# Regrouping the products of a software-pipelined slot by their column width

**Profile.** One profiled execution on the slowest core, in us unless ns is written; L12 is line 12 of the kernel. 1 busy time (PEld: TensorE's weight loads), 2 busy tenths in 40 slices (PEclk: granted clock), 3 DMA queues, 4 the chain that ended last, 5 costly groups with the idle time before them and its releaser, 6 DMA issues.

```text
span 3789.3 us, 224561 instructions
## 1 busy us (share of the span) xinstructions
PE 3617.0 (95%) x88978; PEld 3037.5 (80%) x88978; DVE 2458.5 (65%) x10716; ACT 1460.8 (39%) x5317; POOL 1362.4 (36%) x3151
## 2 busy tenths in 40 slices
PE   6789999999999999999999999999999999988987
PEld 5678888888888888888888888888888885444444
DVE  8777777777777777777777777777777772111111
ACT  8633333333333333333333333333333332333332
POOL 6424444444444444444444444444444441000000
PEclk8899999999999999999999999999999999999999
DMA  5200000000000000000000000000000001121112
GB/s 172 54 8 12 11 12 11 11 11 11 11 12 11 11 11 11 12 11 11 11 11 11 12 11 11 11 11 11 12 11 11 11 8 37 53 75 53 53 51 61
DMA packets 219010, 90.06 MB, mean 24 GB/s; under 512 B 139952, under 2 KB 205904, under 8 KB 218704
## 3 DMA queue, kind: packets, MB, share of 16 engines
q1 hardware_dynamic: 218832, 87.28, 8.9%
HBM read 53.70 MB, written 33.55 MB: 23 GB/s over the span
## 4 chain that ended last, share of the span: by engine, by line
PE 52%; DVE 14%; issue 13%; POOL 12%; ACT 5%; POOLq 2%; DVEq 1%; ACTq 1%; DMA 0%; SPq 0%
PE bank L877 13%; PE bank L954 6%; PE bank L865 6%; PE bank L1034 6%; PE bank L947 5%; PE bank L1018 5%; PE bank L898 3%; ACT Y L574 3%; POOL CI L423 2%; DVE ACC L688 2%; POOL R L472 2%; POOL R L453 2%; PE bank L1042 2%; PE bank L922 1%; PE bank L931 1%
## 5 line engine op out<-in xcount | busy, mean ns | idle before, releaser
L877 PE MATMUL bank<-WHH,H 128*32 128x128 f32 x32768 | 1097.9, 275 | 34.4 <-DVE H L656 34.3
L877 PEld LDWEIGHTS bank<-WHH,H 128*32 128x32 f32 x32768 | 857.0, 110 | 137.2 <-DVE H L656 88.1
L865 PE MATMUL bank<-WIH,INP 128*32 128x128 f32 x16384 | 635.8, 273 | 1.5 <-DVE INP L705 1.5
L688 DVE SCALAR_TENSOR_TENSOR ACC<-bank,GR,ACC 128x128 f32<-128x128 f32 x1792 | 512.8, 332 | 0.8 <-ACT ACC L528 0.3
L865 PEld LDWEIGHTS bank<-WIH,INP 128*32 128x32 f32 x16384 | 468.9, 110 | 1.9 <-DVE INP L705 1.8
L1034 PEld LDWEIGHTS bank<-Y,VT 128*32 128x32 f32 x8192 | 162.3, 108 | 318.5 <-ACT Y L574 309.3
L545 ACT ACTIVATE EX<-MX 128x1 f32<-128x1 f32 x256 | 75.4, 295 | 832.7 <-DVE MX L737 832.7
L521 ACT ACTIVATE HTOK<-bank 128x128 f32<-128x128 f32 x1024 | 279.4, 273 | 260.6 <-PE bank L877 258.9
L787 DVE TENSOR_SCALAR bank<-INP,SH 128x512 f32<-128x512 f32 x66 | 49.6, 753 | 505.8 <-ACT Y L574 505.8
L574 ACT ACTIVATE Y<-bank 128x32 f32<-128x32 f32 x1024 | 202.6, 198 | 416.9 <-PE bank L1034 416.9
L1042 PE MATMUL bank<-INP 128*32 128x512 bf16 (+1 forms) x4096 | 350.4, 344 | 3.0 <-issue 3.0
(11 more groups left out here) (157 smaller groups left out, 7184.4 us busy)
## 6 DMA issues: line engine op xcount, KB each, us to landing
CI<-in_x SPq DMA_DIRECT2D x64, 256.0 KB, 2.6
XR<-in_x SPq DMA_DIRECT2D x32, 512.0 KB, 4.7
lt_rows<-LC SPq DMA_DIRECT2D x256, 64.0 KB, 1.6
XR<-lt_rows SPq DMA_DIRECT2D x32, 512.0 KB, 4.0
out<-X SPq DMA_DIRECT2D x8, 2048.0 KB, 10.0
WHH<-in_w_hhT SPq DMA_DIRECT2D x1, 1024.0 KB
X<-in_conv_w SPq DMA_DIRECT2D x1, 576.0 KB
WIH<-in_w_ihT SPq DMA_DIRECT2D x1, 512.0 KB
```

Source lines behind the costliest of these rows:

```text
L688: ins = nc.vector.scalar_tensor_tensor(acc[:, :], src, GR[:, e:e + 1], acc[:, :], ALU.mult, ALU.add)
L865: mm(pre[B * j:B * j + B, 0:128].rearrange("p (k i) -> p k i", k=KH), INP[:, par, k, t * B:(t + 1) * B], of_group(WIH[:, k, :], j), start= ...
L877: last = mm(bPRE[t % 2][B * j:B * j + B, 0:128].rearrange("p (k i) -> p k i", k=KH), H[:, ph, k, pt, :], of_group(WHH[:, k, :], j), start= ...
```

**Starting point.**

| What | Value |
|---|---|
| Time, median of 3 runs | 3791.55 us (3790.15 to 3794.19) |
| The profiled execution | 3791.35 us |
| Its span in the profile | 3789.3 us |
| Mean granted TensorE clock | 0.99 of full speed |
| Busy: TensorE products (PE) | 3617.0 us, 95% |
| Busy: TensorE weight loads (PEld) | 3037.5 us, 80% |
| Busy: VectorE (DVE) | 2458.5 us, 65% |
| Busy: ScalarE (ACT) | 1460.8 us, 39% |
| Busy: GpSimd (POOL) | 1362.4 us, 36% |

**Task.**

```python
# layer 0: batch-normed tokens, a tanhshrink projection, a tanh recurrence over 1024 positions
x = x + L0_conv(_ln_c(x))          # inp = tanhshrink(seq @ w_in.T + b_in)
                                   # h = tanh(inp @ w_ih.T + b_ih + b_hh + h @ w_hh.T); out = h @ w_out.T + b_out
t = to_tokens(x)
t = t + L0_ffn(_ln_t(t))           # 8 experts of 128x128, the best 2 by a router, weighted sum with expert biases
x = from_tokens(t)
# layer 1: a recurrence over 32 rows, and one over 1024 positions
x = x + L1_conv(_ln_c(x))          # out = relu(conv1d_9taps(x_row + out_of_row_above) + bias)
t = to_tokens(x)
t = t + L1_ffn(_ln_t(t))           # Wx batch-normed; y = sigmoid(wx_t + y @ V.T)
x = from_tokens(t)
```

**Patch.** On TensorE the product of the last-part weights (wx), the experts' biases (into bT) and the input products of the next slot's step 0 now stand behind step 2; T1, the taps, the experts and the transposes all stand behind step 3; the product with WOUT is split, three quarters behind step 0 and the last quarter behind step 1. On VectorE the experts are summed one by one into a single ACC2, spread between the other operations, and the biases are added at the end from PSUM; the copy of the biases on ScalarE is gone. State 3 is transposed behind the statistics of the router's tokens, and its tanh on ScalarE goes ahead of the convolution's eviction and the exponential. On GpSimd the gather for the next slot goes behind TC's split, and the sum T3C is made in two halves.

```diff
...
                     pool.wait_ge(conv_ps, q >> 1)
                     wait_first(pool, y_ready, q >> 1, pool_waits)
                     operands(q >> 1, b0, row, 0)
-                if "z" in nxt:
-                    wait_first(pool, z_ps, i, pool_waits)
-                    gather(i + 1, 1 - s)
                 if "ln" in on:
                     wait_first(pool, mv3_ready, l + 1, pool_waits)
                     nc.gpsimd.tensor_scalar(V3[:, :], MV3[:, 1:2], EPS_T, None, ALU.add).then_inc(pv3, 1)
...
                     nc.gpsimd.tensor_copy(TCH[:, :], TC[:, :]).then_inc(tch_ready, 1)
                     pool.wait_ge(tch_ready, o + 1)
                     nc.gpsimd.tensor_tensor(TCL[:, :], TC[:, :], TCH[:, :], ALU.subtract).then_inc(tcl_ready, 1)
+                if "z" in nxt:
+                    wait_first(pool, z_ps, i, pool_waits)
+                    gather(i + 1, 1 - s)
                 if "put" in on:
                     wait_first(pool, mv2_ready, n + 1, pool_waits)
                     nc.gpsimd.tensor_scalar(V2[:, :], MV2[:, 1:2], EPS_C, None, ALU.add).then_inc(pv2, 1)
...
                     wait_first(pool, t4_ps, q - 1, pool_waits)
                     here = X[:, bass.ds(b0, 2 * IMGS), bass.ds(row * WW, WW)]
                     t3 = T3C[:, :].rearrange("p (b w) -> p b w", w=WW)
-                    nc.gpsimd.tensor_tensor(t3, here, Y[:, bass.ds(b0, 2 * IMGS), :], ALU.add).then_inc(t3c_ready, 1)
-                    wait_first(pool, t3c_ready, (q >> 1) + 1, pool_waits)
+                    for k in range(2):
+                        nc.gpsimd.tensor_tensor(t3[:, k * IMGS:(k + 1) * IMGS, :],
+                                                X[:, bass.ds(b0 + k * IMGS, IMGS), bass.ds(row * WW, WW)],
+                                                Y[:, bass.ds(b0 + k * IMGS, IMGS), :], ALU.add).then_inc(t3c_ready, 1)
+                    wait_first(pool, t3c_ready, q + 1, pool_waits)
                     nc.gpsimd.tensor_copy(here, t3).then_inc(x3_ready, 1)
 
             run(slot)(pool)
...
                         act.wait_ge(tanh_done, STEPS * g + t + 1)
                         bias(t)
                 step(0)
-                if "put" in on:
-                    act.wait_ge(acc_ps, n + 1)
-                    act.wait_ge(t23_ps, n)
-                    nc.scalar.copy(ACC[:, :], bT[:, 0:C]).then_inc(acc_sb, 1)
                 step(1)
                 if "z" in on:
                     act.wait_ge(z_ps, i + 1)
...
                                                     bias=ZB[:, k:k + 1])
                     last.then_inc(th_ready, 1)
                 step(2)
+                step(3)
                 if "conv" in on and (s + LAG["conv"]) % 2 == 1:
                     act.wait_ge(conv_ps, (q >> 1) + 1)
                     nc.scalar.activation(Y[:, bass.ds(((q >> 1) & (PER_ROW // 2 - 1)) * 2 * IMGS, 2 * IMGS), :],
...
                 if "moe" in on:
                     act.wait_ge(mx_ready, o + 1)
                     nc.scalar.activation(EX[:, :], MX[:, 0:1], ACT.Exp, scale=-1.0, bias=MX[:, 1:2]).then_inc(e_ready, 1)
-                step(3)
                 if "put" in on:
                     act.wait_ge(t23_ps, n + 1)
                     nc.scalar.copy(X[:, :, bass.ds((n & (GROUPS - 1)) * STEPS, STEPS)].rearrange("p b s -> p s b"),
...
                         nc.vector.transpose(H[:, 1 - s, :, t, :], HTOK[:, :].rearrange("p (k i) -> p k i", k=KH)
                                             ).then_inc(h_sb, 1)
 
+                def expert(e):
+
+                    src = EPS_BANKS[e // 4][:, (e % 4) * C:(e % 4 + 1) * C]
+                    if e == 0:
+                        ins = nc.vector.tensor_scalar(ACC2[:, :], src, GR[:, 0:1], None, ALU.mult)
+                    else:
+                        dve.wait_ge(comb, NE * n + e)
+                        ins = nc.vector.scalar_tensor_tensor(ACC2[:, :], src, GR[:, e:e + 1], ACC2[:, :], ALU.mult, ALU.add)
+                    ins.then_inc(comb, 1)
+
                 state(0)
                 if is_late(i) and i == LATE:
                     nc.vector.bn_aggr(MV4[:, :], WXS[:, 0:EARLY, :].rearrange("p t s -> p (t s)"))
...
                     tok = tokens_at(s, on)
                     dve.wait_ge(t4_ps, l + 1)
                     nc.vector.bn_stats(ST3[:, :], tok).then_inc(st3, 1)
+                if "put" in on:
+                    dve.wait_ge(moe_ps, n + 1)
+                    expert(0)
+                if "ln" in on:
                     wait_first(dve, st3, l + 1, dve_waits)
                     nc.vector.bn_aggr(MV3[:, :], ST3[:, :]).then_inc(mv3_ready, 1)
+                if "put" in on:
+                    for e in range(1, 4):
+                        expert(e)
+                state(1)
                 if "moe" in on:
                     dve.wait_ge(o_ps, o + 1)
                     dve.wait_ge(xr_ld, 16 * ((o >> 3) + 1))
...
                         TC[:, :].rearrange("p (s b) -> p s b", s=STEPS), bM[:, 0:TOK].rearrange("p (s b) -> p s b", s=STEPS),
                         BOUT[:, 0:1], src.rearrange("p b s -> p s b"), ALU.add, ALU.add).then_inc(tc_ready, 1)
 
-                def experts(es):
-
-                    for e in es:
-                        src = EPS_BANKS[e // 4][:, (e % 4) * C:(e % 4 + 1) * C]
-                        acc = (ACC, ACC2)[e % 2]
-                        if e >= 2:
-                            dve.wait_ge(comb, NE * n + e - 1)
-                        if e == 1:
-                            ins = nc.vector.tensor_scalar(ACC2[:, :], src, GR[:, 1:2], None, ALU.mult)
-                        else:
-                            ins = nc.vector.scalar_tensor_tensor(acc[:, :], src, GR[:, e:e + 1], acc[:, :], ALU.mult, ALU.add)
-                        ins.then_inc(comb, 1)
-
-                if "put" in on:
-                    dve.wait_ge(acc_sb, n + 1)
-                    dve.wait_ge(moe_ps, n + 1)
-                    experts(range(0, 2))
-                state(1)
-                if "put" in on:
-                    experts(range(2, 6))
+                if "put" in on:
+                    expert(4)
                 if "ln" in on:
                     dve.wait_ge(r3_ready, l + 1)
                     nc.vector.tensor_scalar(LTOK[:, :], tok, MV3[:, 0:1], R3[:, 0:1],
                                             ALU.subtract, ALU.mult).then_inc(l_tok, 1)
+                if "put" in on:
+                    expert(5)
                 if "z" in on:
                     dve.wait_ge(th_ready, i + 1)
                     for k in range(KI):
...
                             INP[:, s, k, :], bZ[:, k * TOK:(k + 1) * TOK], ZB[:, k:k + 1], TH[:, k, :],
                             ALU.add, ALU.subtract)
                     last.then_inc(inp_ready, 1)
+                if "put" in on:
+                    expert(6)
                 state(2)
+                if "put" in on:
+                    expert(7)
                 if "wx" in on and s != LAG["wx"] % 2:
                     dve.wait_ge(wx_ps, w + 1)
                     nc.vector.bn_stats(WXS[:, bass.ds((w >> 1) & (GROUPS // 2 - 1), 1), :].rearrange("p t s -> p (t s)"),
                                        bZ[:, 256:256 + 2 * TOK]).then_inc(wxs, 1)
                 if "put" in on:
-                    experts(range(6, NE))
                     dve.wait_ge(comb, NE * n + NE)
-                    nc.vector.tensor_tensor(ACC[:, :], ACC[:, :], ACC2[:, :], ALU.add).then_inc(comb_done, 1)
+                    dve.wait_ge(acc_ps, n + 1)
+                    dve.wait_ge(t23_ps, n)
+                    nc.vector.tensor_tensor(ACC[:, :], ACC2[:, :], bT[:, 0:C], ALU.add).then_inc(comb_done, 1)
                 if "put" in on:
                     dve.wait_ge(comb_done, n + 1)
                     nc.vector.bn_stats(ST2[:, :], ACC[:, :]).then_inc(st2, 1)
...
                     nc.vector.bn_stats(ST1[:, :], bT[:, 0:C]).then_inc(st1, 1)
                     wait_first(dve, st1, o + 1, dve_waits)
                     nc.vector.bn_aggr(MV1[:, :], ST1[:, :]).then_inc(mv1_ready, 1)
+                state(3)
                 if "put" in on:
                     dve.wait_ge(r2_ready, n + 1)
                     nc.vector.tensor_scalar(XLT[:, :], ACC[:, :], MV2[:, 0:1], R2[:, 0:1], ALU.subtract, ALU.mult
...
                     dve.wait_ge(e_ready, o + 1)
                     nc.vector.tensor_copy(IXF[:, :], IX[:, :])
                     nc.vector.tensor_scalar(DN[:, :], EX[:, :], 1.0, None, ALU.add).then_inc(gate, 1)
-                state(3)
-                if "moe" in on:
                     dve.wait_ge(gate, 5 * o + 2)
                     nc.vector.reciprocal(G_1[:, :], DN[:, :]).then_inc(gate, 1)
                     dve.wait_ge(gate, 5 * o + 3)
...
                         last.then_inc(pre_ready, 1)
                     if t < STEPS - 1 and "rnn" in on:
                         inputs(t + 1, 1 - s)
-                    if t == STEPS - 1 and "z" in on:
```

(58 more changed lines are left out.)

**Predicted.** TensorE was taken to set the pace, its products nearly filling the 11.42 us slot. A new 0.85 us wait for INP against 0.45 saved was given as net +0.45 us in 256 slots, about +115 us: 3,905 us, range 3,820 to 3,955.

**Outcome.** The kernel now needs 6.3% more time.

The changed kernel takes 4032.27 us (median of 4 runs, 4029.3 to 4033.39) against 3792.87 us of the kernel before, taken beside it: a ratio of 1.0626 (95% interval 1.0612 to 1.0641). It is slower by 239.4 us, or 0.94 us in each of the 256 slots (239.4 / 256). The direction was as forecast; the size was twice the forecast 113 us, and the time lies above the stated range.

A forecast was written before the change was run, and what follows sets the result against it.

The forecast's parts named there:

- the forecast 113 us: Whole kernel: predicted slower, net +0.45 us in each of 256 slots, about +115 us, 3,905 us in all; slower 0.76.
- this wait: TensorE behind step 2, before the product with FWT and first input products: idle for this slot's INP some 0.85 us.
- 5.15 us after the slot's start: TensorE reaches the wait for INP after 3.85 us for steps 0 and 1 with gaps, plus 0.81 and 0.46.
- INP was to end at 6.0: VectorE, working in order through state 0, statistics, experts, state 1, TC and LTOK, ends INP at about +6.0 us.
- The 0.49: VectorE ahead of TC: 0.49 us of issue time, before 0.45 us of TC's own.
- 0.45 saved: TensorE, per slot: 0.37 us from one full-width loss and the state wait, plus about 0.08 behind the taps.
- the 0.45 that the forecast went by: Net loss per slot after the saving: +0.45 us in each of 256 slots, about +115 us.
- two pauses of 0.20 us: TensorE before a full-width product following 32-column ones: 0.20 us lost twice a slot; one gap removes one.
- The pause behind the taps: TensorE's first 32-column load behind the taps starts about 0.08 us late; this was to go once.
- the 0.17 us at the slot's end: TensorE waits 0.17 us for the last state, its tanh behind the exponential on ScalarE; moving state 3 removes it.
- The rival in the prediction: VectorE's issue time overlaps waits, chain keeps shorter spacing, INP in time: saved 0.45 us stands alone, 3,676 us; faster 0.20.

**Why the prediction had the direction right and the size wrong.**

- **The main cause is a new wait on TensorE.** With the next slot's first input products and the last-part product moved behind step 2, TensorE asks there for INP, the tanhshrink output that VectorE makes in the same slot, and stands idle 1.27 us in every slot (101.7 us in 80 slots), about 325 us in 256. With the normed tokens and one expert moved behind INP on VectorE, and a further expert behind state 2, the wait fell to 0.70 us and the kernel took 3921 us in place of 4032; with z's product a gap earlier, and INP earlier on VectorE with it, it was gone and the kernel took 3822 us, the full-width products still all in one gap.
- **The prediction named this wait but set it at 0.85 us; that is the step that failed.** Its terms: TensorE was to reach the wait 5.15 us after the slot's start, and did so at 5.18. INP was to end at 6.0 and ended at 6.20, mostly because TC, which stands ahead of INP on VectorE, waited for the product with WOUT, whose last quarter now stands behind step 1: 0.67 us of idle time ahead of TC, where 0.49 had been put in. The 0.49 was the smaller of two values that alternate in the kernel before: in every second slot TC waited for WOUT's product there too, with 0.81 us of idle time. In both kernels TC then starts 0.71 us after that product's modelled end. And INP's end was taken as TensorE's restart, while the next load came 0.23 us later. Together, less the 0.03 by which TensorE came later, this is 0.40 us in this slot; on average the wait was 0.42 us longer than forecast, about 108 us of the 127 that the forecast fell short.
- **The sum had a slip of its own.** 0.85 us of new wait less 0.45 saved is 0.40 us a slot, about 102 us, and not the 0.45 that the forecast went by. By its own terms it should have been some 13 us lower, still further from the result.
- **A second wait was not foreseen.** The taps, moved to the slot's last gap, make Y, the convolution's evicted output, late, and so T3C, the sum of X and Y, and the last transpose waits 0.42 us for it in every second slot. With T3C formed without Y the kernel took 3985 us, so this is worth 47 us. Both waits add up with what is saved: +1.27 + 0.21 - 0.41 - 0.12 (unlisted pauses ahead of the recurrent products) = +0.95 us a slot, where 0.94 was measured. Against the forecast this makes 108 us for INP and 54 for T3C, less 20 for what was saved beyond 0.45 and 13 for the slip: 129 us, where 127 were missing.
- **What the change saves was sized about right, 0.45 us forecast against 0.53, in part by luck.** Of the two pauses of 0.20 us ahead of a full-width product that follows 32-column ones, one went as said. The Trainium skill, TensorEngine Tiling (Array Packing), Key Properties, has it that changing the tiling mode drains TensorE. The traces agree in so far as TensorE's loads stand idle 0.20 us on the way to full width, once a slot after and twice before. The pause behind the taps went too: 0.12 us a slot, net of a new one ahead of step 0, where 0.08 had been put in. But the 0.17 us at the slot's end was read as a wait for the state: it is there in the changed kernel too, with the state long ready. What the state really cost was the longer wait in every other slot, 0.40 us in place of 0.17, so that term came out near its size by a wrong reading.
- **The rival in the prediction, INP in time and 3676 us, failed twice.** VectorE's idle time ahead of TC stayed, and the experts in one chain started 0.38 us apart and not at the 0.25 of the old sum in two accumulators. And even with INP in time the slot gave the saving back to three small waits (for T3C, for the experts' sum ahead of T1, for the state behind step 0), and the kernel took 3822 us, 0.7% more than before. Moving state 3 alone in the kernel before gave no gain either: 29 us slower, as tanh 3 ahead of Y's eviction made T3C late by more than the state had cost (0.26 us a slot of waiting for T3C against 0.12 saved).
- **Left open:** how much the single chain of experts costs by itself. Its slower spacing shows on VectorE, but TC waited for WOUT's product behind it (the sum of four experts ended at 1514.79, the product at 1515.13), and the old sum in two accumulators wasn't tried in the new order.

**What to carry to other kernels.**

When a product is moved to another gap, place its operand in time first: follow the producing engine's program order from the last thing that it must wait for, and count that engine's issue time and the consumer's restart as well as the operations. Moving work behind a different step changes its whole chain downstream, so look for the last consumer in the slot too, here the transpose of T3C, reached from the taps by way of ScalarE and GpSimd. A saving on the bounding engine shows in the time only as far as the other engines' orders are as early as the new order asks; here a plain reordering of two operations on VectorE was worth nearly half of the loss.

**What the runs showed of the hardware.**

- The restart after a wait for VectorE took 0.23 us in this place (INP's end at 1517.63, load at 1517.86), where two more semaphore waits follow the one for INP in the kernel's order; step 0's restart after its wait for the state in the kernel before took 0.05 us (state's end at 1515.56, load at 1515.61). Whether the further waits make the difference was not shown.
- VectorE starts an operation before the one ahead has ended. The rows below are four expert sums before, on two accumulators in turn, and three of after, each waiting for the one ahead: 1.09 us for four, about 0.25 us from start to start with 0.34 us each (the spacing is an estimate, (1.09 - 0.34) / 3), against 1.12 us for three, about 0.38 us from start to start with 0.35 us each, an estimate in the same way. A single chain of sums loses this overlap here.

```profile
1519.86 1.09 DVE L688 SCALAR_TENSOR_TENSOR ACC<-bank,GR,ACC 128x128 f32<-128x128 f32 x4
```

```profile
1513.67 1.12 DVE L665 SCALAR_TENSOR_TENSOR ACC<-bank,GR,ACC 128x128 f32<-128x128 f32 x3
```
